# Layer 1 of a GATv2 edge pass: a quad's sums after all its projections, relus combined in two pairs

### Which function is being tuned?

```python
def gatv2_layer(x, src, dst, Wl, Wr, att, bias, n_nodes, heads):
    xl = (x @ Wl).reshape(N, heads, Dh)
    xr = (x @ Wr).reshape(N, heads, Dh)
    e = jax.nn.leaky_relu(xl[src] + xr[dst], 0.2)
    logits = jnp.einsum('ehd,hd->eh', e, att)
    m = jax.ops.segment_max(logits, dst, num_segments=n_nodes)
    a = jnp.exp(logits - m[dst])
    denom = jax.ops.segment_sum(a, dst, num_segments=n_nodes)
    alpha = a / denom[dst]
    out = jax.ops.segment_sum(alpha[:, :, None] * xl[src], dst, num_segments=n_nodes)
    return out.mean(axis=1) + bias
```

### What does the change do?

In layer 1, TensorE does all four projections of a body in a row, then the sums of four units, then the logits. VectorE takes the running chain first and combines later in the body, one quad earlier than before (lag 1). It forms two pairs of relus in place instead of one tile of four, and the logits take both pairs with two sets of four small matmuls. Layer 2 keeps its order. The small sign tables are now formed in both layers.

```diff
+                link(dve.tensor_tensor(lay.sign_pair[:], lay.sign[:, C - 2:C - 1], lay.sign[:, C - 1:C], ALU.mult))
...
-                        pe.wait_ge(s["combined"], c.val(NQ * (C - 1), (q + 1) * (C - 1)))
+                        pe.wait_ge(s["combined"], c.val(NQ * C // 2, (q + 1) * C // 2))
...
-                    for j in range(Q):
-                        ins = pe.matmul(ps_l[32 * j:32 * j + 32, 0:T], lay.sign_sum[:],
-                                        f[g % 3][:, j * T:(j + 1) * T], start=False, stop=True)
+                    for pair in range(C // 2):
+                        for j in range(Q):
+                            ins = pe.matmul(ps_l[32 * j:32 * j + 32, 0:T], lay.sign_part[:, 2 * pair, :],
+                                            rl[(C * g + 2 * pair) % NE][:, j * T:(j + 1) * T], start=False, stop=pair == C // 2 - 1)
...
+                    add = c.after(3) and bc.there()
                     for half in range(2):
-                        if c.after(3) and bc.there():
+                        if add and lay.norm:
                             sums(bc, bq, 2 * half)
                             sums(bc, bq, 2 * half + 1)
                         if (c.after(1) or q >= 1) and zc.there():
                             for part in range(C // 2 * half, C // 2 * (half + 1)):
                                 project(zc, zq, part)
+                    if add and not lay.norm:
+                        for n in range(Q):
+                            sums(bc, bq, n)
...
-                    if part == 0 and (c.after(1) or q >= 3) and lay.norm:
+                    if part == 0 and (c.after(1) or q >= 3):
                         act.wait_ge(s["logit_ready"], c.val(NQ, q - 2))
-                    elif part == 0 and (c.after(1) or q >= 3):
-                        act.wait_ge(s["combined"], c.val(NQ * (C - 1), (C - 1) * (q - 2)))
...
-                def combine(c, q, part):
+                def combine(c, q, pair):
                     g = c.slot(XR) * NQ + q
-                    dve.wait_ge(s["relu_done"], c.val(NQ * C, C * q + part + 1))
-                    if part == 1 and (c.after(1) or q >= 3):
-                        dve.wait_ge(s["logit_ready"], c.val(NQ, q - 2))
-                    if part > 1:
-                        dve.wait_ge(s["combined"], c.val(NQ * (C - 1), (C - 1) * q + part - 1))
-                    dve.scalar_tensor_tensor(out=f[g % 3][:], in0=rl[(C * g + part) % NE][:], scalar=lay.sign[:, part:part + 1],
-                                             in1=rl[(C * g) % NE][:] if part == 1 else f[g % 3][:],
+                    dve.wait_ge(s["relu_done"], c.val(NQ * C, C * q + 2 * pair + 2))
+                    dve.scalar_tensor_tensor(out=rl[(C * g + 2 * pair) % NE][:], in0=rl[(C * g + 2 * pair + 1) % NE][:],
+                                             scalar=lay.sign_pair[:] if pair else lay.sign[:, 1:2],
+                                             in1=rl[(C * g + 2 * pair) % NE][:],
                                              op0=ALU.mult, op1=ALU.add).then_inc(s["combined"], 1)
...
-                    cc, cq = lag(c, q, 2)
+                    cc, cq = lag(c, q, 1)
...
+                    if add:
+                        run(bc, bq, 0)
+                        run(bc, bq, 1)
+                    if q < 3 and has3:
+                        weigh(three, q + 1)
+                    if q == 3 and has1:
+                        forward(one)
+                    if q == 4 and has1:
+                        backward(one)
+                    if add:
+                        run(bc, bq, 2)
+                        run(bc, bq, 3)
+                    if q == 3 and has1:
+                        carry(one)
+                    if q == 4 and has1:
+                        maxima(one)
+                        less(one)
+                    if mix:
+                        for pair in range(C // 2):
+                            combine(cc, cq, pair)
+                    if q == 0 and has2:
+                        lowering(two)
+                    if q == 1 and c.back(-1).there():
+                        spread_hot(c.back(-1))
+                    if q == 2 and has2:
+                        sum_hot(two)
+                        keep_scale(two)
+                    if q == 3 and has2:
+                        weigh(two, 0)
+                    if q == 4 and has1:
+                        stage_row(one)
```

More of the change, by code:

```diff
@@ L661, in prepare_layer @@
     lay.sign = sbuf(nc, ctx, lay.nm + "sign", [128, C])
+    lay.sign_pair = sbuf(nc, ctx, lay.nm + "sign_pair", [128, 1])
     lay.sign_sum = sbuf(nc, ctx, lay.nm + "sign_sum", [128, 128 // Q])
@@ L779, in _ @@
                 link(dve.tensor_scalar(lay.sign[:, 1:C], lay.sign[:, 1:C], lay.sign[:, 0:1], None, ALU.mult))
-                if lay.norm:
+                link(dve.tensor_tensor(lay.sign_pair[:], lay.sign[:, C - 2:C - 1], lay.sign[:, C - 1:C], ALU.mult))
+                if True:
                     link(dve.tensor_copy(lay.sign_part[:, 0, :], lay.sign_sum[:]))
@@ L890, in edge_pass @@
         rl = [sbuf(nc, ctx, f"{nm}rl{r}", [128, QT]) for r in range(NE)]
-        f = [sbuf(nc, ctx, f"{nm}f{r}", [128, QT]) for r in range(3)]
         lg = [sbuf(nc, ctx, f"{nm}lg{r}", [128, SL]) for r in range(3)]
@@ L1336, in body @@
                 def body(c, q):
-                    cc, cq = lag(c, q, 2)
+                    cc, cq = lag(c, q, 1)
                     bc, bq = lag(c, q, 15)
-                    mix = (c.after(1) or q >= 2) and cc.there()
+                    mix = (c.after(1) or q >= 1) and cc.there()
                     add = c.after(3) and bc.there()
@@ L1344, in body @@
                     has3 = c.after(3) and three.there()
[L1345 to L1376, removed]
@@ new lines, in body @@
+                    if lay.norm:
+                        for n in range(Q):
+                            if add:
+                                run(bc, bq, n)
+                            if q == 0 and n == 1 and has3:
+                                weigh(three, 1)
+                            if q == 0 and n == 3 and has2:
+                                lowering(two)
+                            if q == 1 and n == 1 and has3:
+                                weigh(three, 2)
+                            if q == 1 and n == 3 and c.back(-1).there():
+                                spread_hot(c.back(-1))
+                            if q == 2 and n == 1 and has3:
+                                weigh(three, 3)
+                            if q == 2 and n == 3 and has2:
+                                sum_hot(two)
+                                keep_scale(two)
+                            if q == 3 and n == 0 and has1:
+                                forward(one)
+                            if q == 3 and n == 1 and has1:
+                                carry(one)
+                            if q == 3 and n == 3 and has2:
+                                weigh(two, 0)
+                            if q == 4 and n == 0 and has1:
+                                backward(one)
+                            if q == 4 and n == 1 and has1:
+                                maxima(one)
+                            if q == 4 and n == 2 and has1:
+                                less(one)
+                            if q == 4 and n == 3 and has1:
+                                stage_row(one)
+                        return
```

### Where does the old version spend its time?

One profiled execution on the slowest core, in us unless ns is written; L12 is line 12 of the kernel. 1 busy time (PEld: TensorE's weight loads), 2 busy tenths in 40 slices (PEclk: granted clock), 3 DMA queues, 4 the chain that ended last, 5 costly groups with the idle time before them and its releaser, 6 DMA issues. The chain is left out here.

```text
span 3822.6 us, 89063 instructions
## 1 busy us (share of the span) xinstructions
PE 3144.5 (82%) x31400; PEld 1862.8 (49%) x31400; DVE 2677.4 (70%) x6673; ACT 1943.5 (51%) x5497; POOL 2514.4 (66%) x1949
## 2 busy tenths in 40 slices
PE   0369999999999999994629799797997979559886
PEld 0235555555555555553515455354554535347663
DVE  3538888888888888896645466464664647489972
ACT  3346556656666566641316455454554534158761
POOL 4588787687687687406378888888888870557620
PEclk9989999999999999996759899898998988579997
DMA  3323333333333333214222233232332322211210
GB/s 61 60 51 72 81 81 84 74 88 84 75 83 82 79 83 84 70 55 103 50 47 62 59 71 75 61 75 61 69 76 60 76 59 43 40 32 37 45 40 22
DMA packets 417513, 249.11 MB, mean 65 GB/s; under 512 B 258174, under 2 KB 380450, under 8 KB 416563
## 3 DMA queue, kind: packets, MB, share of 16 engines
q0 software_dynamic: 97392, 70.80, 10.8%
q10 hardware_dynamic: 237600, 89.88, 9.2%
q1 hardware_dynamic: 82086, 82.74, 8.7%
HBM read 135.21 MB, written 105.95 MB: 63 GB/s over the span
## 5 line engine op out<-in xcount | busy, mean ns | idle before, releaser
L1011 PE MATMUL L_e_ps_z<-L_e_xT,L_w_abs 128*128 128x500 f32 x2700 | 1384.4, 623 | 193.1 <-ACT L_e_rl L1127 192.5
L598 POOL DMA_INDIRECT L_e_tiles<-in_x_dram,src_tile x800 | 1116.6, 1396 | 342.3 <-issue 233.5
L598 POOL DMA_INDIRECT L_e_tiles<-x_d,src_tile x800 | 1013.5, 1267 | 250.2 <-issue 240.2
L1127 ACT ACTIVATE L_e_rl<-L_e_ps_z 128x500 f32<-128x500 f32 x1350 | 778.7, 586 | 575.5 <-PE L_e_ps_z L1011 574.5
L1319 DVE SCALAR_TENSOR_TENSOR L_e_acc<-L_e_acc,L_e_row,L_e_ps_v 128x130 f32<-128x130 f32 (+1 forms) x1440 | 449.3, 312 | 624.0 <-PE L_e_ps_v L1073 452.3
L1011 PEld LDWEIGHTS L_e_ps_z<-L_e_xT,L_w_abs 128*128 128x128 f32 x2700 | 445.3, 191 | 479.9 <-issue 371.5
L642 ACT ACTIVATE L_e_xs<-L_e_tiles 125x64 f32 x1800 | 308.8, 249 | 392.4 <-issue 272.1
L1073 PEld LDWEIGHTS L_e_ps_v<-L_e_xs,L_e_p 125*64 125x64 f32 x8400 | 319.7, 142 | 357.7 <-issue 175.7
L1073 PE MATMUL L_e_ps_v<-L_e_xs,L_e_p 125*64 125x65 f32 x8400 | 427.4, 236 | 18.3 <-DVE L_e_acc L1319 15.1
L1118 ACT ACTIVATE L_e_xT<-L_e_ps_x 128x500 f32<-128x500 f32 x450 | 264.8, 588 | 236.5 <-PE L_e_ps_x L998 236.2
L1230 DVE SCALAR_TENSOR_TENSOR L_e_f<-L_e_rl,L_sign,L_e_f 128x500 f32<-128x500 f32 x450 | 330.2, 734 | 10.2 <-ACT L_e_rl L1127 7.4
(11 more groups left out here) (323 smaller groups left out, 4221.5 us busy)
## 6 DMA issues: line engine op xcount, KB each, us to landing
L_v_d<-L_e_acc ACTq DMA_DIRECT2D x225, 260.0 KB, 3.2
L_e_dlb<-dloc_d SPq DMA_DIRECT2D x90, 468.8 KB, 4.8
L_v_d<-L_e_acc ACTq DMA_DIRECT2D x225, 130.0 KB, 2.9
L_e_tiles<-in_x_dram,src_tile POOLq DMA_INDIRECT x800
L_e_tiles<-x_d,src_tile POOLq DMA_INDIRECT x800
L_e_lim<-limits_d SPq DMA_DIRECT2D x180, 39.1 KB
L_max_d<-L_e_me SPq DMA_DIRECT2D x45, 78.1 KB
L_e_lim<-limits_d SPq DMA_DIRECT2D x180, 19.5 KB
```

Source lines behind the costliest of these rows:

```text
L598: pool.indirect_dma_start(lay.tiles[:, g % TR * D:(g % TR + 1) * D], None, lay.x_rows, bass.IndirectOffsetOnAxis(k.src_tile[:, g:g + 1], 0 ...
L1011: pe.matmul(ps_z[part % ZR][:, 0:QT], lay.w_abs[:, part * 128:(part + 1) * 128], xT[q][:], start=True, stop=True).then_inc(s["z_ready"], 1)
L1127: act.activation(rl[n % NE][:], ps_z[part % ZR][:, 0:QT], ACT.Relu, scale=1.0 - SLOPE).then_inc(s["relu_done"], 1)
```

### How long did it take before?

| what | value |
|---|---|
| median of 3 runs | 3817.87 us |
| profiled execution: its time, its span | 3824.4 us, 3822.6 us |
| PE / DVE / ACT / POOL busy over the whole span | 82% / 70% / 51% / 66% |
| layer 1's edge pass | most of the stretch from 190 to 1900 us |
| one projection's PE weight load (L1011, PEld), mean over both layers | 191 ns |
| one VectorE combine (L1230), mean | 734 ns |
| one ScalarE relu (L1127), mean | 586 ns |

### Faster or slower?

Change in run time: +2.8%.

The kernel after takes 3924.65 us (median of 8 runs, 3919.32 to 3929.72); the kernel before, run beside it, 3818.08 us. The ratio is 1.0279 (95% interval 1.0268 to 1.0291): 106.6 us slower. The profiled execution of after has a span of 3924.0 us against 3822.6 us.

A forecast was written before the change was run, and what follows sets the result against it. TensorE was taken to set the pace in layer 1's edge pass. Per chunk, 1.4 us in the first quad plus 4 x 0.24 gave 2.4 us, times 45 chunks 107 us: forecast 3920 us, range 3845 to 3955.

The forecast's parts named there:

- 2.4 us a chunk: Layer 1's edge pass: 1.4 us in a chunk's first quad plus 4 x 0.24 in the others; times 45, 107 us.
- VectorE's saved combine: Layer 1's edge pass: one of three 0.73 us combines per quad saved, said to buy nothing by itself.
- the third projection would wait for the first relu: First quad of a chunk: with two PSUM buffers, the third projection stands about 1.2 us until the first relu ends.
- 1.4 us with the logits: First quad of a chunk: 1.15 us lost to the end of the sums, plus 0.24 for logits.
- the saved switch: Projections: merging the two halves saves about one switch, some 0.2 us; in the other four quads the wait eats it.
- 0.24 us would then be left: Other four quads of a chunk: the added set of four logit matmuls remains as a loss of 0.24 us each.
- I take four at 1.2: Sums: merging saves little; two units took 0.61 us, so four are taken at 1.2 us.

### Why the prediction had the right total from partly wrong terms

The main cause of the 106.6 us: the new order leaves side work of ScalarE and of TensorE itself uncovered, so TensorE, which had next to no idle time before, waits. With the loading of the block offsets moved up and the row copies put behind the relus, and everything else of the change kept, the kernel took 3765.39 us. By the ratios to the kernel before, run beside each, that is 155 us (4.05%) less than the change as made, and 1.3% less than the kernel before. Of the 155 us the load moved up alone gave 68, and the copies moved in a chunk's first quad alone 53. The other part of the loss is the logits' second set of matmuls: alone, in the old order, it cost 49 us. Against both stands what the merged order saves on TensorE, which the sum leaves at about 155 + 49 - 107 = 97 us, 0.43 us a quad. No run has the merged order alone, but the rows of a quad give the same: 0.25 us less in turn and sums, and 3.74 - 3.56 = 0.18 less in the projections.

The prediction said 3920 us, and 3924.65 was measured. It built this from 2.4 us a chunk (its own sum, 3818 + 107, is 3925), and the chunk did grow by 2.39 us on the mean. But the terms were others, and that the total agreed is in part luck:

- That TensorE bounds the pass and VectorE's saved combine is worth nothing was right. With the pairs alone VectorE's busy time in a stretch of 400 us fell from 353.80 to 310.62 us, and the kernel became 49 us slower, about what the second logit set takes (0.21 us in 225 quads).
- That the third projection would wait for the first relu in a chunk's first quad, because the offsets and row copies come first on ScalarE, was right in mechanism: it stands 1.02 us a chunk, against about 1.2 forecast. What this adds to the quad, 1.4 us with the logits, was too high: the quad grew by 0.86 us on the mean, and by 1.04 in the chunk shown (6.83 to 7.87). Putting the copies behind the relus in that quad alone gave 53 us back.
- That in the other four quads the wait for the relu would just eat the saved switch was right: the projections took 3.77 us against 3.74 in two halves, and 3.56 once the copies came after the relus. That 0.24 us would then be left in each of these quads was wrong. The step that failed is the saving at the sums and the turn, put at next to nothing ("I take four at 1.2"): the sums of four units took 1.09, and the turn, no longer followed by sums, 0.65 instead of 0.75. Those 0.25 us paid for the logits' 0.21, and the fourth quad cost 6.29 us against 6.30.
The Trainium skill, page "Perfetto Trace Analysis", section "Identifying the Most-Contended Engine", warns that the busy share of matmuls is no good measure of how close a kernel is to its roofline, because pipelined instructions look smaller in the trace. Here this holds: TensorE was busy 398.30 of 400 us before, and the quad of 6.30 us could still be done in 6.09 with more matmuls in it.

What it takes to cover the load was not measured by itself and stays open. The runs show 1.34 us bare behind sums that take 1.09, and nothing bare behind two projections that take 1.87. But the length of the matmul work right in front is not the whole of it. In the first chunks no sums run yet, and the load follows four projections in a row; there 0.23 us is bare even in the kernel before, behind 3.84 us of matmuls, and none with the load moved up between the second and the third:

```profile
235.57 3.84 PE L1011 MATMUL L_e_ps_z<-L_e_xT,L_w_abs 128*128 128x500 f32 x8
239.64 0.42 PE L1023 MATMUL L_e_ps_l<-L_e_xT,L_w_lin 128*32 128x125 f32 x8 [0.23 <-issue]
```

### What carries over to other kernels?

When work is reordered on an engine without idle time, list for each stage what the moved work had been covering: another engine's copies ahead of a release, and the engine's own register loads and waits. Look for these in lines that the diff does not touch. When a merge saves switches, look whether side work has to move with it: here the same change lost 2.8% with the side work left in place and gained 1.3% with two blocks of it moved.

### What did the runs show of the hardware?

- Loading 20 offsets into registers left TensorE standing 1.31 to 1.91 us behind the sums, 16 short matmuls (32 records), and not at all when issued behind two f32 projections of 128x500 that follow sums or are followed by two more. Behind four projections in a row, in the first chunks, it left 0.23 to 0.27 us.
- A full set of projections, eight records of the profile, took 3.56 us when nothing held it back and 3.77 us when the third one waited for the first relu, and the matmul rows showed no idle bracket in either case. The weight loads did show it, as 0.86 us idle against 0.65, and the step from start to start of the next group shows it too.
- One more set of four 128x125 matmuls of 32 columns each added 0.21 us behind an equal set, half of the 0.40 us that the row of a single set shows, since neighbouring rows overlap.
